# Four graph layers on one core: every second wave's values fetched on ScalarE's DMA queue in the weighted pass

**Trace summary.** How to read it: one execution, slowest core, us unless ns; L and a number is a source line. 1 busy time by engine, 2 the same in 40 slices (tenths; PEclk the granted TensorE clock), 3 DMA queues, 4 the chain that set the end, 5 groups by cost and what they waited for, 6 DMA issues and landing times. The chain is left out here.

```text
span 4210.5 us, 69690 instructions
## 1 busy us (share of the span) xinstructions
PE 2831.2 (67%) x12039; PEld 2117.6 (50%) x12040; DVE 1823.7 (43%) x4891; ACT 926.2 (22%) x3024; POOL 2685.5 (64%) x2809
## 2 busy tenths in 40 slices
PE   6565685555855568666678787776556766655697
PEld 3444444344444444444447676644445555654483
DVE  5222252222522226444463333422223766667885
ACT  2111231111311113111122232321112211111233
POOL 3777767777677776777727777357776377775000
PEclk8777797777977779787889999976777888787799
DMA  7222222222222222222212222012221255543250
GB/s 172 55 55 55 55 89 55 55 55 54 90 55 55 55 54 89 55 55 55 55 44 54 54 54 54 23 52 55 55 55 46 71 153 158 154 153 121 95 165 16
DMA packets 161997, 310.42 MB, mean 74 GB/s; under 512 B 60775, under 2 KB 84654, under 8 KB 161218
## 3 DMA queue, kind: packets, MB, share of 16 engines
q0 software_dynamic: 92704, 203.66, 18.6%
q1 hardware_dynamic: 62626, 102.68, 7.5%
q10 hardware_dynamic: 6400, 1.65, 0.2%
HBM read 246.12 MB, written 61.65 MB: 73 GB/s over the span
## 5 line engine op out<-in xcount | busy, mean ns | idle before, releaser
L736 POOL DMA_INDIRECT ring<-m_tab,idx x1504 | 1435.1, 954 | 538.1 <-issue 500.1
L1814 PE MATMUL ps<-oh,ring 128*128 128x256 f32 (+1 forms) x2816 | 878.9, 472 | 496.4 <-DMA ring<-m_tab,idx 283.9
L1814 PE MATMUL ps<-nodes,ring 128*128 128x256 f32 (+1 forms) x2624 | 819.1, 473 | 419.6 <-DMA ring<-m_tab,idx 238.6
L862 ACT ACTIVATE ring<-ring 128x128 f32 x2256 | 486.9, 295 | 2147.3 <-DMA ring<-m_tab,idx 866.5
L1814 PEld LDWEIGHTS ps<-oh,ring 128*128 128x128 f32 x2816 | 620.4, 245 | 651.4 <-issue 555.2
L1814 PEld LDWEIGHTS ps<-nodes,ring 128*128 128x128 f32 x2624 | 582.4, 246 | 566.3 <-issue 471.4
L736 POOL DMA_INDIRECT ring<-x_tab,idx x752 | 714.6, 950 | 238.5 <-issue 228.6
L1254 DVE TENSOR_SCALAR oh<-iota,dl 128x256 f32<-128x256 f32 x1200 | 370.4, 379 | 944.7 <-PE ps L1814 937.7
L1254 DVE TENSOR_SCALAR nodes<-iota,dl 128x256 f32<-128x256 f32 x1194 | 369.3, 379 | 729.5 <-PE ps L1814 729.5
L736 POOL DMA_INDIRECT ring<-kv_tab,idx x416 | 404.5, 972 | 135.3 <-issue 126.5
L1814 PE MATMUL ps<-wpad,rts 128*128 128x128 f32 x832 | 158.7, 368 | 182.4 <-DVE pw L1554 182.4
(11 more groups left out here) (287 smaller groups left out, 2708.2 us busy)
## 6 DMA issues: line engine op xcount, KB each, us to landing
nodes<-m_tab SPq DMA_DIRECT2D x4096, 0.5 KB
rec<-m_tab ACTq DMA_DIRECT2D x2560, 0.5 KB
nodes<-x_tab SPq DMA_DIRECT2D x2048, 0.5 KB
ve_dr<-pw SPq DMA_DIRECT2D x52, 512.0 KB
ring<-ve_dr SPq DMA_DIRECT2D x52, 512.0 KB, 3.5
ring<-m_tab,idx POOLq DMA_INDIRECT x1504, 2.5
m_tab<-ring SPq DMA_DIRECT2D x75, 256.0 KB, 2.2
ring<-x_tab,idx POOLq DMA_INDIRECT x752, 2.9
```

Of the source, the lines that this page charges most:

```text
L736: pool.indirect_dma_start(rows[:, j, :], None, table, bass.IndirectOffsetOnAxis(ap=idx[:, wave * WV + j:wave * WV + j + 1], axis=0)).then_ ...
L862: ins = nc.scalar.activation(ring_flat[:, ds(r[j], P)], rows[:, j, :], ACT.Copy)
L1814: return T.matmul(o, lhsT, rhs, start=start, stop=stop, skip_group_check=True)
```

**Timings so far.**

| what | us |
|---|---|
| median of 3 runs | 4212.77 (4208.55 to 4221.69) |
| the profiled execution's own time | 4212.35 |
| its span in the trace | 4210.5 |
| busy over the span: TensorE / GpSimd / VectorE / ScalarE | 2831.2 / 2685.5 / 1823.7 / 926.2 |
| first load of the weighted pass issued | 3943.27 |
| last matmuls of the weighted pass begin | 4111.77 |

**Task.**

```python
q = (x @ Wq + bq).reshape(n, H, C)                 # H = 8 heads, C = 16
k = (x @ Wk + bk).reshape(n, H, C)
v = (x @ Wv + bv).reshape(n, H, C)
e = (edge_attr @ We).reshape(-1, H, C)
alpha = jnp.einsum('ehc,ehc->eh', q[dst], k[src] + e) / jnp.sqrt(jnp.float32(C))
ex = jnp.exp(alpha - segment_max(alpha, dst)[dst])
denom = segment_sum(ex, dst)
msg = (v[src] + e) * (ex / (denom[dst] + 1e-16))[:, :, None]
out = segment_sum(msg.reshape(-1, H * C), dst)
```

**Patch.** A helper `load_values` issues one wave's load on the engine that it is given. SyncE's loop keeps the even waves of each turn. ScalarE issues the odd ones, each right ahead of its wait and copy for the same wave, so behind its copy for the wave before. ScalarE also waits once, ahead of its first turn, until all stores to `ve_dr` have landed, as SyncE does.

```diff
--- before.py
+++ after.py
@@ -519,6 +519,12 @@
                 for u in range(RING):
                     body(i + 1, u, i * RING + u)
 
+        def load_values(eng, t, u):
+
+            eng.wait_ge(b_used, t * RING + (u + 1))
+            eng.dma_start(ring[:, u, 0:WV // 2, :].rearrange("p a b -> p (a b)"),
+                          ve_dr[ds((t * RING + u) * P, P), :]).then_inc(b_ld[u], 16)
+
         def weigh_turns(body):
 
             def run(eng):
@@ -687,10 +693,8 @@
                 sp.wait_ge(a_st[b], 16 * (WAVES // 2 + 1))
             sp.wait_ge(s_pe, PE[f"exE{HEADS - 1}"])
             with sp.Fori(0, TURNS) as i:
-                for u in range(RING):
-                    sp.wait_ge(b_used, i * RING + (u + 1))
-                    sp.dma_start(ring[:, u, 0:WV // 2, :].rearrange("p a b -> p (a b)"),
-                                 ve_dr[ds((i * RING + u) * P, P), :]).then_inc(b_ld[u], 16)
+                for u in range(0, RING, 2):
+                    load_values(sp, i, u)
             rows_out(3)
             for c in range(2):
                 sp.wait_ge(ln_dma[c], LN_DMA(4, c))
@@ -998,12 +1002,16 @@
 
             def weigh(t, par, last):
                 for u in range(RING):
+                    if u % 2:
+                        load_values(act, t, u)
                     act.wait_ge(b_oh, t * RING + (u + 1))
                     nc.scalar.activation(ohb[:, u, :, :], b_hot[u], ACT.Copy).then_inc(b_ohb, 1)
                 if not last:
                     ex_parts(t + 1, 1 - par)
 
             ex_parts(0, 0)
+            for b in range(2):
+                act.wait_ge(a_st[b], 16 * (WAVES // 2 + 1))
             weigh_turns(weigh)(act)
             act.wait_ge(s_dv, DV["den3"])
```

**Effect.** New time over old: 1.0035, so close to no change.

| | before | after |
|---|---|---|
| median, us (13 runs each) | 4209.78 (4204.05 to 4221.69) | 4224.27 (4218.98 to 4230.95) |
| profiled execution's own time / its span, us | 4212.35 / 4210.5 | 4228.0 / 4226.2 |
| first load of the weighted pass issued, us | 3943.3 | 3946.1 |
| VectorE's reduction behind its last matmuls (`recT<-ps`) begins | 4113.9 | 4129.5 |
| the weighted pass, from the one to the other | 170.6 | 183.4 |

The kernel is slower: the ratio is 1.0035, 95% interval 1.0025 to 1.0044, some 15 us. The two traces differ by 15.7 us of span: 12.8 us arise in the weighted pass, 2.8 us before it. The stages ahead of the pass, which no kernel here changes, vary by more than that from trace to trace (in the traces of this document the pass begins between 3928.9 and 3946.1 us), so the length of the pass is the sharper measure, and the experiments are read by it and by the times.

What follows compares the result with a forecast made beforehand. The prediction took TensorE's matmuls to bound the weighted pass before; a new loop's 10 us plus 5 us for late and overlapping loads gave +15 us on 4213, so 4228 us, range 4212 to 4254.

Steps and rivals of the forecast that it cites:

- TensorE bounds the pass, so a second queue can win nothing: Weighted pass: TensorE's matmuls are 93.8% of the chain of waits; VectorE multiplies two waves ahead, so load waits cost nothing.
- The odd loads now form a loop over two waves, which is longer than TensorE's pace: Weighted pass: load, multiplication, comparison, copy, next odd load take 6.6 us per two waves, 13.6 us a turn against 12.8.
- The issue goes out while the copy runs, not behind its end: ScalarE's odd loads: issued behind the copy's start; if behind its end (1.06 us), loop 7.6 us, whole +35 to 40 us.
- The loop adds 10 us over 13 turns: Weighted pass: turns of 13.6 us in place of 12.8 add about 10 us over 13 turns.
- Overlapping pairs of loads and the late first one: 5 us: Weighted pass: first odd load leaves some 3 us later, overlapping pairs may land a little later; about 5 us more.
- The sum: Whole kernel: the loop's 10 us and the 5 us for late and overlapping loads make +15 us on 4213.
- The way to no loss: loads alone land 0.4 us sooner: Weighted pass: loads travelling alone land 0.4 us sooner, loop fits TensorE's 12.8 us, time stays 4215; within 0.3%: 0.35.

**Why the prediction was right, and which terms were mis-sized.**

The main cause of the measured slowdown has two parts, and the larger needs the smaller. By moving the odd waves' loads behind ScalarE's copy of the wave before, the change closes a loop (load, multiplication, comparison, copy, next odd load), so that every odd load's full latency sits on the path; and it lets SyncE's load of an even wave, which nobody needs yet, go out up to 1.8 us ahead of slot 3's load, which everybody waits for. That stretches slot 3's load by 0.8 us. With the hold alone, on one queue and with the odd load first, a turn takes 12.96 us and the weighted pass grows by 2.3 us. With the even load ahead, the turn takes 13.84 us and the pass grows by 13.7 us on one queue; with the change, 13.78 us and 12.8 us on two. With two queues and the even load held back, the pass grows by 3.1 us and the time can't be told from that of the kernel before (ratio 1.0001, 0.9990 to 1.0011).

- **TensorE bounds the pass, so a second queue can win nothing.** Right. TensorE waited for no other engine there; with ScalarE issuing the odd loads one copy sooner, the pass took 170.5 us beside 170.6.
- **The odd loads now form a loop over two waves, which is longer than TensorE's pace.** Right. Loads took 41.8% of the chain of waits in the pass, where matmuls had 93.8%. Holding the odd loads a further 1.06 us, until the copy had ended, cost another 30.4 us over 26 odd waves, so the loop passes on each delay in full.
- **The issue goes out while the copy runs, not behind its end.** Right. The load was issued at 3983.84, the copy ran from 3983.63 to 3984.69. That decided between +15 and +35 to 40 us: with the odd loads held until the copy's end, on one queue, the kernel took 4236.24 us, 31.2 over the kernel before.
- **The loop adds 10 us over 13 turns.** This term was mis-sized: alone it is 2.3 us. The prediction took 3.95 us from copy to multiplication (3.70 from the first load of a burst of four, 0.25 for the issue); where the odd load goes out first, the median was 3.68 us for slot 1 and 3.78 for slot 3. From multiplication to the next copy it took 2.64 us, and 0.4 us more once a turn; the medians in the same trace were 2.60 and 2.93. The loop is then 13.0 us a turn and not 13.6, beside TensorE's 12.8.
- **Overlapping pairs of loads and the late first one: 5 us.** This term was too small: with slot 3's stretch at 4.56 us and not 3.78 the pass grew by another 11.4 us (184.27 - 172.83). The late first load's own part was not measured apart.
- **The sum.** +15 us were forecast and 14.5 us measured, because two errors cancel: 2.3 and 11.4 us were measured on one queue where 10 and 5 were put (the changed kernel's own pass grew by 12.8). The right total was partly luck; the mechanism and its side were not.
- **The way to no loss: loads alone land 0.4 us sooner.** Half true. Alone they did land some 0.2 us sooner, and the loop then nearly fits, as the two runs with the odd load first show. But in the changed kernel slot 3's load isn't alone.

The Trainium skill, "DMA: Bandwidth & Descriptors", section "Issuing engines are not separate DMA queues", says that loads issued by different engines run on the same DMA engines and interleave, and that issuing from several saves only issue time. By that rule the second queue changes neither the landing nor the pass, and these runs agree: 4.55 us on two queues and 4.56 us on one for the same order, 3.82 and 3.78 us for the other order. How the earlier load stretches the later one isn't settled by this: the last section has what the packets show.

**What to carry to other kernels.**

A load's issue inherits everything that its engine does ahead of it. Before moving an issue to a busier engine, walk round from the load through its users back to the instruction ahead of the issue: if that closes a loop, the ring's depth no longer hides the latency, and the loop's length has to be compared with the pace of the bounding engine. A slot's release alone should gate a prefetch; here one copy sooner on the same engine was enough.

When a loop has a load in it, look at the order in which all loads go out. Here it was worth 11.4 us of the pass on one queue, and the second queue by itself nothing: hold back the transfers that nobody waits for, or issue the urgent one first.

**What the runs showed of the hardware that was not expected.**

A 512 KB load alone landed in 3.3 to 3.6 us in most turns, at either queue. In the changed kernel SyncE's load went out 0.4 to 1.8 us ahead of slot 3's in ten turns, and slot 3's took 3.8 to 4.6 us in all ten; it went out 2.4 to 3.3 us ahead of slot 1's in twelve turns, and slot 1's took 3.3 to 3.5 us. An earlier load on the same queue stretched the later one as much as one on the other queue. The earlier load keeps its time: on one queue with the odd load first and an even one 0.6 to 0.9 us behind it, the odd ones took 3.3 to 3.6 us and the even ones 4.0 to 4.8 us.

The two loads don't simply share busy DMA engines. In the pair at 3982.0 and 3983.8 us, the packets of SyncE's load had ended at 3985.3 by the trace's packet records, only 0.45 us behind the first packet of slot 3's. In the next such pair, at 3995.9 and 3997.8 us, it was 0.07 us, and slot 3's load still took 4.09 us. In the first pair slot 3's packets then moved by themselves, and still more slowly than those of slot 1's load do (the changed kernel's view of DMA queues, from 3985.3 to 3987.8 and from 3992.3 to 3994.6 us: packets, MB, busy share of the 16 engines):

```profile
q10 hardware_dynamic: 134, 0.48, 60.1%
q10 hardware_dynamic: 144, 0.52, 72.8%
```

Why an earlier load slows the later one beyond its own end stays open.

Before, TensorE's granted clock was 1.00 from 3963 us to the end of the pass, with TensorE busy for 49.3 of 50 us. In the changed kernel it was 1.00 from 3966 to 4046 us with TensorE busy for 75.3 of 80 us, and between 0.86 and 0.95 in the stretches of some 20 us from there to 4127 us; 16 matmuls took up to 3.52 us there in place of 2.05. Before it fell, from 3948 to 4046 us, TensorE had waited for others for 5.7 us in all. The lower clock did not lengthen the turns: the six from 3963.6 to 4046.5 us took 13.82 us on average, the four from there to 4101.9 us 13.84 us.
